# A fused text encoder and joint attention kernel: the first joint norm and projections are spread over the last text step, and the last down products are cut into thirds

## The edit

The first pair's statistics go to the top of the last text step on VectorE and its normalisation to the middle of it; its transposes go to the middle of the step on TensorE (PSUM banks 5 and 6), and ScalarE makes the copy to SBUF. The first half of the projection of queries and values goes between `mlp_in` and the up products of that step, the second half ahead of `weigh`; the two halves of the key projection go to either side of `turn_back`. The output projection of the step comes after the first joint scores instead of before them. At the end, two of the six chunks of the second to last pair's image product go ahead of `j_last_mlp_in(0)`, the second group's copy of `jx1T` is shared by VectorE and ScalarE (with a bank for each), and the last two down products are cut into thirds that alternate with the last up product and with each other.

```diff
 # ScalarE
+            def first_xT():
+                act.wait_ge(x_T_ps, 1)
+                src = banks_m[0:KD, 1:3, :]
+                a.activation(xT[:, :, :, 0:NI], src[:, :, T:T + IP].rearrange("p k (u t) -> p k u t", u=2), ACT.Copy)
+                for u in range(2):
+                    i = a.activation(xT[:, :, u, NI:N], src[:, :, u * (T + IP):u * (T + IP) + T], ACT.Copy)
+                i.then_inc(x_T0, 1)
...
                 if not last:
                     hT_copy(s + 1, False)
+                else:
+                    first_xT()
                 prob_T(s, 2, first)
...
                 prob(s, 5)
+                if last:
+                    j_queries_and_values(0, 0, 2)
...
+            def j_last_x1T_low():
+                cols = GROUPS[1][0]
+                n = cols.stop - cols.start
+                act.wait_ge(j_x1T_ps, LAST + 2)
+                act.wait_ge(j_up, 4 * LAST)
+                a.activation(jx1T[0:KD, 1, cols], bank[0][0:KD, 0:n], ACT.Copy).then_inc(j_x1T_low, 1)
...
-            j_queries_and_values(0, 0, 2)
+            step(STEPS - 1, False, last=True)
             j_queries_and_values(0, 1, 3)
-            transposed_attention(STEPS - 1, False)
+            weighed_out(STEPS - 1, False)
             j_keys(0, 0, 0)
             j_keys(0, 1, 1)
+            transposed_attention(STEPS - 1, False)
 # VectorE (GpSimd: x_rstd(0) at the top of the last step)
             def step(s, first, second=False, last=False):
+                if last:
+                    x_stats(0)
                 mask_and_max(s, 0, first)
...
                 mask_and_max(s, 3, first)
+                if last:
+                    x_apply(0)
...
-            x_apply(0)
-            xT_copy(0, 0)
+            x_stats(1)
             normalise(STEPS - 1, False)
-            x_stats(1)
             x_apply(1)
+            j_lowest(0, 0, 1, 2, 3)
             first_sum(STEPS - 1)
-            j_lowest(0, 0, 1, 2, 3)
             first_norm(STEPS - 1, False)
 # TensorE
                 score(s, 1, first)
+                if last:
+                    j_inputs(0, 5)
                 if z is not None:
                     mlp_down(z, 1)
...
+                if last:
+                    pe.wait_ge(x_T0, 1)
                 if y is not None:
                     mlp_in(y)
                 if not last:
                     project_qk8(s + 1)
+                else:
+                    pe.wait_ge(s_jw, 16 * 11)
+                    pe.wait_ge(s_vset, 1)
+                    pe.wait_ge(s_masked, group(s, 4))
+                    j_project(0, 0, 2, False)
...
-            j_inputs(0, 0)
+            j_project(0, 1, 3, False)
             weigh(STEPS - 1)
+            j_project(0, 0, 0, True)
             turn_back(STEPS - 1)
-            j_project(0, 0, 2, False)
-            j_project(0, 1, 3, False)
+            j_project(0, 1, 1, True)
             transpose_attention(STEPS - 1, last=True)
-            j_project(0, 0, 0, True)
-            j_project(0, 1, 1, True)
-            project_out(STEPS - 1)
-
-            j_scores(0, 0)
             pe.wait_ge(s_gelu[2], STEPS - 1)
             j_turn_values(0, 0, 4)
-            pe.wait_ge(s_aT, STEPS)
+
+            j_scores(0, 0)
+            project_out(STEPS - 1)
             j_turn_values(0, 1, 5)
...
             j_weigh(B - 1)
+            j_mlp_down(LAST - 1, 2, (0, 2))
             j_last_mlp_in(0)
...
             j_last_project(1)
-            j_mlp_down(LAST - 1, 2)
+            j_mlp_down(LAST - 1, 2, (2, FC))
             j_last_down(0)
             j_last_mlp_in(1)
             pe.wait_ge(j_out, third(LAST - 1, 2))
-            for i in range(3):
-                j_last_up(1, i)
-            j_last_down(1)
-            j_last_down(2)
+            j_last_up(1, 0)
+            j_last_up(1, 1)
+            j_last_down(1, 0, 2)
+            j_last_up(1, 2)
+            j_last_down(1, 2, 4)
+            j_last_down(2, 0, 4)
+            j_last_down(1, 4, FC)
+            j_last_down(2, 4, FC)
```

More of the change, by code:

```diff
@@ L293, in program @@
         x_st, x_mv, x_ve, x_rs, x_n, x_T_ps, x_T = (sem(f"x_{n}") for n in ("stats", "mean_var", "var_eps", "rstd", "norm", "T_ps", "T"))
+        x_T0 = sem("x_T_of_first_pair")
         j_qv_ps, j_qv, j_k_ps, j_k, j_v_ps, j_va = (sem(f"j_{n}") for n in ("qv_ps", "qv", "k_ps", "k", "v_ps", "values"))
@@ L314, in program @@
         j_x1T_ps, j_x1T, j_up, j_gelu, j_down, j_out = (sem(f"j_{n}") for n in ("x1T_ps", "x1T", "up", "gelu", "down", "out"))
+        j_x1T_low = sem("j_last_x1T_second_features")
         block = ctx.enter_context(nc.Block())
@@ L446, in with_bias, with x_rstd @@
                 g.tensor_tensor(h1b[:], h1[:, :, 0:D], b2[:].unsqueeze(1).to_broadcast([128, 2, D]), ALU.add).then_inc(s_h1b, 1)
+            def x_rstd(n):
+                pool.wait_ge(x_mv, n + 1)
+                g.tensor_tensor(xve[:], xmv[:, :, 1], eps[:, 1, :], ALU.add).then_inc(x_ve, 1)
+                pool.wait_ge(x_ve, n + 1)
+                g.tensor_tensor(xrs[:], xve[:], neg_half[:], ALU.pow).then_inc(x_rs, 1)
             def step(s, first=False, second=False, last=False):
+                if last:
+                    x_rstd(0)
                 centre_steps(s, 0, 4)
@@ L497, in _ @@
             i.then_inc(j_zero, 1)
[L499 to L503, removed]
             def j_rstd(q, tiles=slice(0, 3), n=None):
@@ L510, in j_rstd @@
                 g.tensor_tensor(jrs[:, tiles], jve[:, tiles], neg_half[:, tiles], ALU.pow).then_inc(j_rs, 1)
-            x_rstd(0)
             x_rstd(1)
@@ L662, in _ @@
                 step(s, False)
-            step(STEPS - 1, False, last=True)
-            weighed_out(STEPS - 1, False)
             def j_queries_and_values(n, half, at):
@@ L714, in j_last_transposed_attention @@
             def j_last_transposed_attention(g):
-                cols, at = GROUPS[g][0], (4, 3)[g]
+                cols, at = GROUPS[g][0], (4, 5)[g]
                 n = cols.stop - cols.start
@@ L808, in _ @@
             j_last_gelu(0, 1)
+            j_last_x1T_low()
             for i in range(3):
@@ L1008, in step @@
                     last_keys(s + 1, False)
-                else:
-                    x_stats(0)
                 if second:
@@ L1040, in xT_copy @@
                 dve.wait_ge(x_T_ps, n + 1)
-                if n:
-                    dve.wait_ge(j_k_ps, 2 * n)
+                dve.wait_ge(j_k_ps, 2 * n)
                 src = (banks_s if at < 4 else banks_m)[0:KD, at % 4:at % 4 + 2, :]
@@ L1152, in j_last_x1T_copy @@
                     dve.wait_ge(j_up, 4 * LAST)
-                v.tensor_copy(jx1T[0:KD, :, cols], bank[at][0:KD, 0:2 * n].rearrange("p (k t) -> p k t", k=KT)).then_inc(j_x1T, 1)
+                two = KT if g == 0 else 1
+                v.tensor_copy(jx1T[0:KD, 0:two, cols], bank[at][0:KD, 0:two * n].rearrange("p (k t) -> p k t", k=two)).then_inc(j_x1T, 1)
             def j_last_sum(t):
@@ L1524, in _ @@
                 step(s)
-            step(STEPS - 1, last=True)
             def in_transposed(src, at):
@@ L1541, in j_project @@
             def j_project(n, half, at, keys):
-                pe.wait_ge(x_T, n + 1)
+                if n:
+                    pe.wait_ge(x_T, n)
+                else:
+                    pe.wait_ge(x_T0, 1)
                 for c in range(JC):
@@ L1655, in j_mlp_down, with last_transposed @@
                     i.then_inc(j_down, 1)
-            def last_transposed(src, g, at):
+            def last_transposed(src, g, *at):
                 n = GROUPS[g][0].stop - GROUPS[g][0].start
@@ L1661, in last_transposed @@
                     for t, rows_, lo in GROUPS[g][1]:
-                        lo = k * n + lo - GROUPS[g][0].start
-                        i = t_.transpose(bank[at][0:KD, lo:lo + rows_], src[0:rows_, t, k * KD:(k + 1) * KD], ident[0:rows_, 0:rows_])
+                        lo = (k * n if at[0] == at[1] else 0) + lo - GROUPS[g][0].start
+                        i = t_.transpose(bank[at[k]][0:KD, lo:lo + rows_], src[0:rows_, t, k * KD:(k + 1) * KD], ident[0:rows_, 0:rows_])
                 return i
@@ L1667, in j_last_transpose_attention @@
                 pe.wait_ge(j_att, third(LAST, (0, 2)[g]))
-                last_transposed(jatt, g, (4, 3)[g]).then_inc(j_aT_ps, 1)
+                last_transposed(jatt, g, *((4, 4), (5, 5))[g]).then_inc(j_aT_ps, 1)
             def j_last_project(g):
@@ L1681, in j_last_mlp_in @@
                 pe.wait_ge(j_n, LAST + 1 + g)
-                last_transposed(jn, g, (5, 2)[g]).then_inc(j_x1T_ps, 1)
+                last_transposed(jn, g, *((5, 5), (2, 0))[g]).then_inc(j_x1T_ps, 1)
             def j_last_up(g, i):
@@ L1688, in j_last_up @@
                 pe.wait_ge(j_x1T, LAST + 1 + g)
+                if g:
+                    pe.wait_ge(j_x1T_low, 1)
                 for m in range(n):
@@ L1693, in j_last_up, with j_last_down @@
                 x_.then_inc(j_up, 1)
-            def j_last_down(t):
```

(31 more changed lines are left out.)

## The computation

```python
h = _L0_tok_ref(x, conv_w, conv_b, pos_table)                  # (8, 36, 192)
t = layer_norm(emb_word[ids] + emb_pos) ; for each of 4 layers:
    q, k, v = heads(t @ Wq + bq), heads(t @ Wk + bk), heads(t @ Wv + bv)
    t = layer_norm(t + band_attention(q, k, v, mask) @ Wo + bo)      # keys within +-64
    t = layer_norm(t + gelu(t @ W1 + b1) @ W2 + b2)
h = concatenate([h, t], axis=1)                                # (8, 164, 192)
a = softmax(q k^T / 4) v of _layernorm(h), 12 heads
h = h + a @ w_o + b_o
h = h + gelu(_layernorm(h) @ in_weight^T + in_bias) @ out_weight
```

## The kernel as it stood

| what | value |
|---|---|
| time, median of 3 | 576.15 us (574.9 to 576.37) |
| profiled execution: time, span | 575.37 us, 573.5 us |
| busy share: PE, PEld | 95%, 81% |
| busy share: DVE, ACT, POOL | 62%, 58%, 31% |
| chain that ended last: PE, DVE, ACT, issue | 83%, 5%, 4%, 3% |
| granted TensorE clock | 0.9 or more in all of the 40 slices |

### Profiler output for the unedited kernel

How to read it: one execution, slowest core, us unless ns; L and a number is a source line. 1 busy time by engine, 2 the same in 40 slices (tenths; PEclk the granted TensorE clock), 3 DMA queues, 4 the chain that set the end, 5 groups by cost and what they waited for, 6 DMA issues and landing times.

```text
span 573.5 us, 16686 instructions
## 1 busy us (share of the span) xinstructions
PE 545.4 (95%) x6447; PEld 464.4 (81%) x6447; DVE 355.7 (62%) x912; ACT 331.5 (58%) x656; POOL 176.6 (31%) x239
## 2 busy tenths in 40 slices
PE   6789999999999999999999999989999999999897
PEld 5668888888898898888888987868677888877886
DVE  6657677676676686676766766855437615616431
ACT  1346776866767758768667677562543453353531
POOL 5724343443353344434434533430100100000000
PEclk9999999999999999999999999999999999999999
DMA  6971011002102002102002010000000000000000
GB/s 96 240 161 13 2 16 17 0 23 49 55 0 31 0 10 62 43 12 29 2 10 56 11 50 1 1 2 3 3 3 2 3 2 22 3 2 19 1 15 23
DMA packets 43260, 15.69 MB, mean 27 GB/s; under 512 B 30619, under 2 KB 42353, under 8 KB 43218
## 3 DMA queue, kind: packets, MB, share of 16 engines
q1 hardware_dynamic: 42834, 14.29, 11.5%
q0 software_dynamic: 384, 0.79, 0.9%
HBM read 14.06 MB, written 1.01 MB: 26 GB/s over the span
## 4 chain that ended last, share of the span: by engine, by line
PE 83%; DVE 5%; ACT 4%; issue 3%; SPq 2%; POOL 1%; DMA 0%; ACTq 0%; DVEq 0%
PE banks_m L1458 10%; PE banks_s L1358 7%; PE banks_m L1427 7%; PE banks_s L1349 6%; PE banks_m L1314 5%; PE banks_m L1332 4%; PE banks_m L1449 4%; PE banks_m L1376 4%; PE banks_m L1402 4%; PE banks_m L1643 4%; PE banks_m L1323 2%; PE banks_m L1293 2%; PE banks_s L1595 2%; PE banks_s L1574 2%; PE banks_m L1653 2%
## 5 line engine op out<-in xcount | busy, mean ns | idle before, releaser
L439 POOL TENSOR_TENSOR ps<-ps,mx 128x512 f32<-128x512 f32 x96 | 100.0, 1042 | 144.3 <-DVE mx L887 144.3
L884 DVE TENSOR_TENSOR ps<-banks_s,mask 128x512 f32<-128x512 f32 x96 | 65.6, 683 | 37.5 <-PE banks_s L1349 37.5
L596 ACT ACTIVATE pT<-banks_s 128x512 f32<-128x512 f32 x96 | 51.4, 585 | 39.7 <-PE banks_s L1358 39.7
L590 ACT ACTIVATE ps<-ps 128x512 f32<-128x512 f32 x96 | 59.4, 629 | 23.7 <-POOL ps L439 23.7
L1458 PE MATMUL banks_m<-w,f 128*128 128x192 f32 x384 | 69.5, 331 | 0.0
L887 DVE TENSOR_REDUCE mx<-ps 128x4 f32<-128x512 f32 x96 | 65.9, 686 | 3.3
L1458 PEld LDWEIGHTS banks_m<-w,f 128*128 128x128 f32 x384 | 61.6, 190 | 5.1 <-issue 5.1
L1075 DVE TENSOR_REDUCE ps<-banks_s 82x3 f32<-82x492 f32 x64 | 38.3, 658 | 33.2 <-PE banks_s L1574 33.2
L1358 PE MATMUL banks_s<-ident,ps 128*128 128x128 f32 x384 | 50.2, 273 | 1.5 <-ACT ps L590 1.5
L1358 PEld LDWEIGHTS banks_s<-ident,ps 128*128 128x128 f32 x384 | 44.1, 141 | 4.7 <-ACT ps L590 2.3
L696 ACT ACTIVATE mask<-banks_s 82x492 f32<-82x492 f32 x64 | 32.1, 574 | 24.9 <-PE banks_s L1595 24.9
(11 more groups left out here) (224 smaller groups left out, 1024.2 us busy)
## 6 DMA issues: line engine op xcount, KB each, us to landing
w<-in_w SPq DMA_DIRECT2D x4, 576.0 KB, 4.1
ln<-in_ln SPq DMA_DIRECT2D x8, 192.0 KB, 3.0
w<-in_w SPq DMA_DIRECT2D x4, 288.0 KB, 3.2
w<-in_w SPq DMA_DIRECT2D x12, 96.0 KB, 3.1
jw<-in_jw SPq DMA_DIRECT2D x2, 576.0 KB
hid<-in_patches SPq DMA_DIRECT2D x1, 864.0 KB
out<-jout SPq DMA_DIRECT2D x8, 96.0 KB
wqk<-in_wqkv SPq DMA_DIRECT2D x8, 72.0 KB
```

The costliest lines, as they stand in the source:

```text
L439: g.tensor_tensor(ps[i][:], ps[i][:], m, ALU.subtract).then_inc(s_centred, 1)
L590: a.activation(ps[i][:], ps[i][:], ACT.Exp, scale=SCALE).then_inc(s_prob, 1)
L596: a.activation(pT[i][:].rearrange("p r t -> p (r t)"), turned_bank(i), ACT.Copy).then_inc(s_pT, 1)
L884: v.tensor_tensor(ps[i][:].rearrange("p (u j) t -> p u j t", u=2), score_bank(i).rearrange("p (u j t) -> p u j t", u=2, j=2), m, ALU.add). ...
```

## On the chip

New time over old: 0.9894, so faster.

| | before | after |
|---|---|---|
| median | 575.52 us (574.66 to 576.37, 4 runs) | 568.88 us (567.98 to 569.93, 4 runs) |
| span of the profiled execution | 573.5 us | 566.2 us |

The ratio is 0.9894, 95% interval 0.9869 to 0.992, that is 6.1 us less (4.6 to 7.5 us). In a second series, with 12 runs beside 17, the same kernel gave 569.89 us beside 573.99 us: ratio 0.9935, interval 0.9904 to 0.9965, 3.7 us less (2.0 to 5.5 us).

A forecast was written before the change was run, and what follows sets the result against it. The prediction took TensorE to bound the kernel in both changed places: 2.7 us from the last text step and its attention plus about 1.0 us at the end, 3.7 us of 576.15, so 572.5 us, range 571.2 to 574.8 us.

The forecast's parts named there:

- The waits in the early stretch: Last text step and its attention: TensorE's waits of 0.74, 1.68 and 0.28 us would go, 2.7 us, all on the path.
- What the second of them was worth: Last text step: TensorE's 1.68 us wait for the normalised joint input, to be won by early input and half query projections.
- That ScalarE keeps pace with its added copy: Last text step: ScalarE fits the copy of the transposes into its 2.63 us idle time and keeps pace with the gelus.
- The next stage should pass that on: After the attention: the stage beginning with the first joint scores is bound by TensorE, so should pass on the 2.7 us.
- The end: Kernel's end: earlier down product chunks, second transposes, a shared jx1T copy and down products in thirds win about 1.0 us.
- The second transposes: Kernel's end: these were held by TensorE itself, not by jn, so about 0.25 us is won there.
- the halved copy: Kernel's end: splitting the 0.57 us copy of jx1T between two engines gives 0.2 us.
- the thirds: Kernel's end: the last down products cut in thirds cover the 0.59 us wait for the last gelu.
- the early term of 2.7 us: Last text step and its attention: 0.74 + 1.68 + 0.28 us of TensorE's waits removed, all on the path.
- may move: Joint projections: TensorE's breaks without a named cause may move with them; given as reason for the range 571.2 to 574.8 us.

## Afterwards

### Why the prediction was too small

**The main cause** of the shorter time is idle time of TensorE in the last text step and its attention that is now filled with the first joint projections. That stretch fell from 38.51 to 34.51 us; with this part of the change alone it took 34.71 us and the kernel 569.97 us beside 574.25 us. With the four projections put back in one block behind the weighing and turning back of the attention, and the norm and transposes left early, the stretch took 38.75 us and the kernel 573.78 us beside 574.25 us: nothing was left of this gain.

**The waits in the early stretch: right.** In the last text step and its attention the prediction counted waits of TensorE of 0.74 us for h1T, 1.68 us for the normalised input and 0.28 us for the weighed copy, 2.7 us in all. All three are gone from the trace of after.

**What the second of them was worth, and why: half right.** The 1.68 us were won because half a projection fills them, not because the input is early. With the input early and no projection there, TensorE waited 1.96 us in the same place for ScalarE's gelus. The prediction had named both moves but not that one without the other brings nothing.

**That ScalarE keeps pace with its added copy: right.** Its idle time before the third turned probabilities went from 2.63 to 1.60 us, and in the trace after TensorE did not wait ahead of `weigh`.

**"The next stage should pass that on": not quite.** TensorE now reaches the turned lowest scores before VectorE has reduced them and waits 0.70 us there. That wait comes with the new order of the scores, the output projection and VectorE's work, and not with TensorE's lead: it was 0.69 us as well with the projections back in one block, where TensorE had no lead. From the next text down product to the last weighing, without the listed breaks, two traces with the old order took 153.1 us (154.33 - 1.23; 154.84 - 1.75), the repeat of the changed kernel 153.5 us (155.23 - 1.72) and its first trace 153.65 us (153.85 - 0.20), so some 0.4 us is lost there.

**The end: right in kind, 0.36 us too small.** 1.0 us was forecast for the end of the kernel; 1.36 us came in each trace with the new end, that of the kernel with the end alone changed among them: from the last weighing to the last sum 20.90 us against 22.26 and 22.28 us. The second transposes came 0.34 us earlier (0.25 forecast), the halved copy gave 0.20 us (0.2 forecast), the thirds 0.85 us where only the 0.59 us wait had been counted, and 0.03 us were lost ahead of that.

**The step that failed is the early term of 2.7 us.** It took only waits with a named releaser. Without the listed breaks, the stretch from the last text step's scores to the next text down product was 37.19 and 37.13 us in the traces of the kernel before and of the one with the end alone changed (38.51 - 0.99 - 0.33; 37.50 - 0.20 - 0.17), and 33.91, 33.89 and 33.91 us in the changed kernel, the one with the early part alone changed and the repeat (34.51 - 0.43 - 0.17; 34.71 - 0.65 - 0.17; 34.40 - 0.32 - 0.17): 3.26 us, 0.56 us more than the three waits. TensorE's busy time in the stretch fell too, from 34.49 us before to 33.73 us after, for the same work. So an interruption costs more than its listed idle time. The first half of a key projection shows it in the trace of before, once split by a break (second pair) and once whole (third pair):

```profile
418.93 1.08 PE L1550 MATMUL banks_m<-xT,jwk 96*32 96x82 f32 x49
420.49 1.06 PE L1550 MATMUL banks_m<-xT,jwk 96*32 96x82 f32 x47 [0.48 <-issue]
...
451.71 1.89 PE L1550 MATMUL banks_m<-xT,jwk 96*32 96x82 f32 x96
```

The two parts are busy for 2.14 us and the whole for 1.89 us, 0.25 us apart, and at the end of the kernel a covered wait of 0.59 us gave 0.85 us. The early stretch had six interruptions before (three waits, three breaks) and two after, so 0.56 us is 0.14 us for each of the four, an estimate. The Trainium skill, page "Perfetto Trace Analysis", section "Summary: the profiler window per engine type", says that the end of a TensorE row in the profile is an estimate; no run here shows how far it is off, so whether the surplus is a restart cost after each interruption or part of the idle time itself stays open.

**The sum.** 3.26 + 1.36 - 0.4 is 4.2 us that the change gives apart from the breaks, against 3.7 us forecast; the medians of the repeat, 573.99 and 569.89 us, lie 4.1 us apart. The first comparison gave 6.1 us by its ratio, and its two traces show from where such a surplus can come. TensorE's first projection started 1.56 us earlier in the trace after, since the first weights had landed; that is ahead of every changed instruction and luck. The listed breaks inside the projections summed to 0.63 us instead of 2.22 us. In the repeat the same kernel's summed to 2.04 us, so their lengths are for the most part luck as well; whether the new order shortens them on average is open, with 0.63, 0.85 and 2.04 us in the changed kernel, the early part alone and the repeat, against 2.22 and 1.95 us in the kernel before and the end alone. The granted clock moves the times too: in the series with the two parts alone, the kernel before had a median of 573.67 us over its 15 executions with a mean granted clock of 1.000, and took 580.09 and 580.8 us in the two with 0.988. Over executions at 1.000 alone, the repeat gives 573.61 us (10) beside 569.2 us (8), 4.4 us less, the end alone 1.4 us and the early part alone 3.7 us less than 573.67 us. So 4.2 to 5.1 us is my estimate of what the change gives. What made up the rest of the first comparison's 6.1 us was not shown: only one execution of each kernel has a trace there, and the clock of the four executions in the median of before is not on record. The intervals of the two comparisons both hold 4.6 to 5.5 us.

**The range was the second fault.** It ended at 571.2 us on the low side, 1.3 us below the forecast of 572.5 us, and widened upward for breaks that "may move"; the measured median is 568.88 us. But a break that is there can also vanish: the trace of before held 2.22 us of them and the late weights of 1.60 us, and 572.5 less both is 568.7 us, so a lower bound near 569 us was to be read from it.

### What to carry to other kernels

When a wait on the critical engine is to be removed, ask what that engine would wait for next in the same place: fill the hole with ready work instead of only making the awaited thing earlier. Take the time of a single trace apart by landmarks, from the first instruction on, before a difference is put down to a change; a difference ahead of the changed code does not belong to the change. Small matmuls in a long dense run can cost more than their busy time: 192 more weight loads and matmuls, 3.8 us of work, took 5.9 to 6.2 us. Slower work between them may help, but that was not settled: the breaks in the first pair's projections were 0.32 to 0.65 us spread out and 0.20 to 1.25 us in a block. Count in both directions that such breaks vary.

### What the hardware showed that I had not expected

Long runs of small matmuls break off at the pace at which blocks of instructions arrive. Six groups of 16 weight loads and matmuls take 1.91 us, so 256 instructions take 2.55 us (128/96 of 1.91); the instruction queue's 16 KB packets came 3.5 to 4 us apart in such a stretch. With the first half of a key projection computed three times over, 288 weight loads and matmuls in a row, breaks of 0.83, 1.26 and 0.61 us stood 128 matmuls apart. The Trainium skill, page "Runtime: NRT & Kernel Launch", section "Instruction fetch mechanics", states refills in blocks of 16 KiB or 256 instructions and that crossing a block is mostly hidden; the block of 256 agrees with the 128 pairs between the breaks here, while "mostly hidden" does not hold for these dense stretches, where the measurement decides.

The length of such a break is not fixed by the program. The same instructions of the second pair's keys had breaks of some 0.15 and 0.20 us in one trace of the changed kernel and of 0.97 and 0.75 us in another, at the same places. Between the same points, from 405 to 425 us, the packets lay 3.5 us apart in the first and 3.5, 4 and 4 us in the second, in slices of 0.5 us (view of DMA, first trace, then the repeat):

```profile
DMA  0000000010000001000000100000010000000000
```

```profile
DMA  0000000001000000100000001000000010000000
```

Why the blocks come slower in some runs was not tested.
